# VectorE's warp reordered over half images, with two product buffers and offsets read in eights

### What does this kernel compute?

```python
x = x + warp(x, fside, angle)              # rotation and shift, bilinear, zero outside
x = x + ffn(x, expert)                     # relu(x wi^T + low-rank terms) wo^T + low-rank terms, F = 2048
x = x + pool(x, W1, b1, v, prompt)         # masked softmax over tanh scores, divided by the count
x = x + layernorm(x + adapter(x, lang)) * gamma[lang] + beta[lang]   # the adapter stage
```

### What does the change do?

The warp is cut into steps that are interleaved over half images. A second product buffer lies over storage of the set-up, so that a half's products may be written while the half before is summed. Offsets are loaded straight from `offs` into fresh registers, eight at a time, without the copy to `offs_now`. `add_warp(1)` and all of the next pair's first half of products stand in the same body, in a new order. ScalarE's weights are made after tiles 1, 6, 10 and 13 of a body, where they were made after 5, 8, 11 and 15. On TensorE `up_low(0)` follows `down_low`. ScalarE's sums for the moments write their unused output to `beta_b`. The diff, cut to its core:

```diff
-        unread = experts[:, cuts_now[-1]:cuts_now[-1] + 8 * D].bitcast(fp32).rearrange("p (k n d) -> p k n d", k=2, n=2)
+        prod_b = experts[:, cuts_now[-1]:cuts_now[-1] + 2 * N_PROD].bitcast(fp32)
...
-                def take_offsets(k, w=w, par=1 - q):
...
-                    v.tensor_copy(offs_now[:, :], offs[:, 2 * par + k, :]).then_inc(dve_chain, 1)
...
+                def offsets(half, part, w=w, par=1 - q):
...
+                    window[w, half, part] = [ctx.enter_context(v.register(name)) for name in names]
+                    first = h * HALF + part * CHUNK
+                    v.load(window[w, half, part], offs[0:1, 2 * par + k, first:first + CHUNK])
...
+                def products(half, start, end, w=w):
+
+                    k, h = half // 2, half % 2
                     n = w * 2 + k
+                    buf = 0 if only_buffer else h
+                    into = prods[buf]
...
                         if m == 0:
                             dve.wait_ge(taps_ready, n * 2 + (h + 1))
+                            ge(dve, dve_chain, summed[buf])
+                            if only_buffer or h == 1:
+                                ge(dve, x1_ready, n)
-                        at = v.snap(regs[m], min_val=0, max_val=OFF_MAX)
+                        at = v.snap(window[w, half, m // CHUNK][m % CHUNK], min_val=0, max_val=OFF_MAX, donate=True)
...
-                if warp:
-                    products(0, 0, 16, 24)
                 if ffn:
                     low_i_part()
                 if there(i, 2):
                     centre(i - 2, 1)
...
+                if warp:
+                    offsets(1, 0)
+                    add_column(0, 1)
+                    offsets(1, 1)
+                    products(1, 0, 4)
                 if tail:
-                    for k in range(2):
-                        residual(k)
+                    residual(0)
+                    residual(1)
+                if warp:
+                    offsets(1, 2)
+                    add_column(0, 2)
+                    offsets(1, 3)
...
+                hidden_low(7)
+                if warp:
+                    add_row(3, 2)
+                    if ahead:
+                        products(0, 8, 12, w + 1)
+                    turn_warp(1)
+                    if ahead:
+                        products(0, 12, 14, w + 1)
                     add_warp(1)
-                hidden_low(7)
-                if warp:
                     x1T_low(0)
                 if tail:
                     adapted(1)
+                if ahead:
+                    products(0, 14, 18, w + 1)
                 if warp:
                     x1T_low(1)
                 if tail:
                     centre(c, 0)
                 if ahead:
-                    products(0, 0, 0, 16, w + 1)
+                    products(0, 18, 26, w + 1)
                 if ffn:
                     low_o_part()
+                if ahead:
+                    products(0, 26, HALF, w + 1)
...
-                    hats = {5: (i + 1, 0, 1), 8: (i + 1, 1, 0), 11: (i + 1, 1, 1)}
+                    hats = {1: (i + 1, 0, 1), 6: (i + 1, 1, 0), 10: (i + 1, 1, 1)}
                     if there(i, -2):
-                        hats[15] = (i + 2, 0, 0)
+                        hats[13] = (i + 2, 0, 0)
...
                     for f in range(2):
                         up_main(f)
-                    up_low(0)
                 if tail:
                     down_low()
                 if ffn:
+                    up_low(0)
                     up_low(1)
```

More of the change, by code:

```diff
@@ L37 @@
 HALF = Q // 2
-LOADED = 32
+CHUNK = 8
 TAPS = 3
@@ L104, in build @@
         ewobT = ob_now.rearrange("p (k d) -> p k d", k=2)
-        unread = experts[:, cuts_now[-1]:cuts_now[-1] + 8 * D].bitcast(fp32).rearrange("p (k n d) -> p k n d", k=2, n=2)
+        N_PROD = TAPS * TAPS * D // 2
+        prod_b = experts[:, cuts_now[-1]:cuts_now[-1] + 2 * N_PROD].bitcast(fp32)
         aw1 = sb("aw1", [128, KT, A])
@@ L121, in build @@
         prompt_row = sb("prompt_row", [1, B], i32)
-        N_WIN, N_PROD, N_TAPS = 2 * NG * RUN, TAPS * TAPS * D // 2, 2 * TAPS * D
+        N_WIN, N_TAPS = 2 * NG * RUN, 2 * TAPS * D
         work = sb("work", [128, N_WIN + N_PROD + N_TAPS])
@@ L126, in build @@
         taps = work[:, N_WIN + N_PROD:]
-        warped = prod[:, 0:D]
         warp_sum = sb("warp_sum", [128, D])
@@ L131, in build @@
         offs = sb("offs", [1, SLOTS, Q], i32)
-        offs_now = sb("offs_now", [1, Q], i32)
         gather_now = sb("gather_now", [128, 2, NG], i32)
@@ L831, in _, with signal @@
             evacuate_low(4)
-            regs = [ctx.enter_context(v.register(f"window_offset{n}")) for n in range(LOADED)]
+            window = {}
             tap = taps.rearrange("p (x t j g i) -> p x t j g i", x=2, t=TAPS, g=NG, i=GP)
             tap_rows = taps.rearrange("p (x t m) -> p x t m", x=2, t=TAPS)
-            prods = prod.rearrange("p (a b j g i) -> p a b j g i", a=TAPS, b=TAPS, g=NG, i=GP)
-            by_column_tap = prod.rearrange("p (a b m) -> p a b m", a=TAPS, b=TAPS)
+            prods = [buf.rearrange("p (a b j g i) -> p a b j g i", a=TAPS, b=TAPS, g=NG, i=GP) for buf in (prod, prod_b)]
+            by_column_tap = [buf.rearrange("p (a b m) -> p a b m", a=TAPS, b=TAPS) for buf in (prod, prod_b)]
+            steps_done = [0]
+            summed, turned, made = [0, 0], [0], [0]
+            def signal(ins):
+                steps_done[0] += 1
+                ins.then_inc(dve_chain, 1)
+                return steps_done[0]
             def add_fractions(a, k, h, par):
@@ L856, in body @@
                 ffn, tail, warp = there(i, 0), there(i, 1), there(i, -1)
-                count = [0]
+                only_buffer = isinstance(i, int) and i == -1
+                at_step = {}
                 def link(ins):
-                    count[0] += 1
-                    ins.then_inc(dve_chain, 1)
-                    dve.wait_ge(dve_chain, count[0])
-                def take_offsets(k, w=w, par=1 - q):
-                    dve.wait_ge(pix_in[2 * par + k], (w - par) * 24 + 48)
-                    count[0] += 1
-                    v.tensor_copy(offs_now[:, :], offs[:, 2 * par + k, :]).then_inc(dve_chain, 1)
-                def load_offsets(h, start, end):
-                    v.load(regs[start:end], offs_now[0:1, h * HALF + start:h * HALF + end])
-                def products(k, h, start, end, w=w):
+                    dve.wait_ge(dve_chain, signal(ins))
+                def offsets(half, part, w=w, par=1 - q):
+                    k, h = half // 2, half % 2
+                    if h == 0 and part == 0:
+                        dve.wait_ge(pix_in[2 * par + k], (w - par) * 24 + 48)
+                    names = [f"offset_{w}_{half}_{part * CHUNK + r}" for r in range(CHUNK)]
+                    window[w, half, part] = [ctx.enter_context(v.register(name)) for name in names]
+                    first = h * HALF + part * CHUNK
+                    v.load(window[w, half, part], offs[0:1, 2 * par + k, first:first + CHUNK])
+                def products(half, start, end, w=w):
+                    k, h = half // 2, half % 2
                     n = w * 2 + k
+                    buf = 0 if only_buffer else h
+                    into = prods[buf]
                     if h == 0 and start == 0:
@@ L887, in products @@
                         wx = tap[:, 1, :, h * (GP // 2) + j, :, row].rearrange("p t g -> p g t")
-                        last = v.tensor_tensor(prods[:, :, :, j, :, row].rearrange("p a b g -> p g b a"), seen,
+                        last = v.tensor_tensor(into[:, :, :, j, :, row].rearrange("p a b g -> p g b a"), seen,
                                                wx.unsqueeze(2).broadcast_to([128, NG, TAPS, TAPS]), ALU.mult)
@@ L891, in products @@
                         last.then_inc(win_used, 1)
-                        dve.wait_ge(win_used, n + 1)
                     elif end == HALF:
[L894 to L911, removed]
-                    elif there(i, -2):
[L913 to L919, removed]
@@ new lines, in products, with add_column @@
+                        made[0] = signal(last)
+                def add_column(half, b):
+                    h = half % 2
+                    taps_of = by_column_tap[0 if only_buffer else h]
+                    if b == 1 and h == 1:
+                        dve.wait_ge(win_used, w * 2 + (half // 2 + 1))
+                    elif b == 1:
+                        dve.wait_ge(dve_chain, made[0])
+                    else:
+                        dve.wait_ge(dve_chain, at_step[half])
+                    at_step[half] = signal(v.tensor_tensor(taps_of[:, 0], taps_of[:, 0], taps_of[:, b], ALU.add))
@@ new lines, in weigh_rows, with next_fractions @@
+                def weigh_rows(half):
+                    h = half % 2
+                    total = by_column_tap[0 if only_buffer else h][:, 0]
```

(178 more changed lines are left out.)

### Where does the old version spend its time?

The page is one execution under the profiler, slowest core; times in us unless marked ns, Lnnn a source line. Parts: engine busy times, 40 slices in busy tenths (PEclk is TensorE's granted clock), DMA queues, the critical chain, the costliest instruction groups (busy, mean ns, idle before and its releaser), DMA issues.

```text
span 2104.0 us, 52029 instructions
## 1 busy us (share of the span) xinstructions
PE 1949.2 (93%) x15166; PEld 1301.7 (62%) x15166; DVE 1913.0 (91%) x6474; ACT 997.3 (47%) x2676; POOL 1057.3 (50%) x1066
## 2 busy tenths in 40 slices
PE   5658999999999999999999999999999999999996
PEld 3435666666666666666666666666666666666663
DVE  8888999999999999999999999999999999999942
ACT  2434444454544554554444454544454454454433
POOL 5324654554565555555554554565546555555201
PEclk9879999999999999999999999999999999999998
DMA  9955555665556656555655665565656555654322
GB/s 226 274 147 137 120 138 141 151 161 142 137 137 146 146 137 166 150 142 129 153 139 139 153 160 137 139 140 144 144 140 167 148 136 136 155 135 121 96 79 71
DMA packets 340310, 302.99 MB, mean 144 GB/s; under 512 B 186562, under 2 KB 264460, under 8 KB 339642
## 3 DMA queue, kind: packets, MB, share of 16 engines
q1 hardware_dynamic: 294234, 184.03, 34.4%
q0 software_dynamic: 42624, 109.35, 21.8%
q10 hardware_dynamic: 3168, 6.29, 0.9%
HBM read 273.71 MB, written 65.70 MB: 161 GB/s over the span
## 4 chain that ended last, share of the span: by engine, by line
DVE 60%; PE 22%; issue 12%; DVEq 5%; ACT 1%; DMA 0%; SPq 0%; POOL 0%; ACTq 0%; POOLq 0%
DVE work L888 24%; PE bank L1399 11%; DVE work L902 4%; DVE work L906 4%; DVE work L900 4%; PE bank L1437 3%; DVE work L923 3%; DVEq L884 3%; PE bank L1331 3%; DVE work L846 3%; DVE xs L927 2%; DVE warp_sum L919 2%; DVE x1T L966 2%; DVE hidden_parts L960 2%; DVE warp_sum L915 2%
## 5 line engine op out<-in xcount | busy, mean ns | idle before, releaser
L612 POOL DMA_INDIRECT work<-strips,gather_now x512 | 774.4, 1512 | 159.0 <-issue 136.4
L1399 PE MATMUL bank<-x1T,wiT 128*128 128x256 f16 x6144 | 750.3, 273 | 7.1 <-ACT hidden_parts L1226 7.1
L1437 PE MATMUL bank<-woT,hidden_parts 128*128 128x512 f16 x3072 | 739.8, 380 | 0.0
L888 DVE TENSOR_TENSOR work<-work 128x72 f32<-128x72 f32 x4096 | 682.5, 285 | 13.5 <-ACT work L1117 6.9
L1399 PEld LDWEIGHTS bank<-x1T,wiT 128*128 128x128 f16 x6144 | 596.5, 98 | 146.5 <-issue 38.2
L1224 ACT ACTIVATE hidden<-bank 128x256 f32<-128x256 f32 x512 | 195.9, 383 | 633.0 <-PE bank L1406 473.0
L1437 PEld LDWEIGHTS bank<-woT,hidden_parts 128*128 128x128 f16 x3072 | 280.0, 98 | 288.6 <-issue 1.1
L608 POOL TENSOR_TENSOR gather_now<-group_now,no_offset 128x8 int32<-128x8 int32 x64 | 40.8, 637 | 647.7 <-DVE work L888 635.9
L1226 ACT ACTIVATE hidden_parts<-bank 128x256 f16<-128x256 f32 x512 | 194.3, 379 | 0.0
L960 DVE TENSOR_TENSOR hidden_parts<-hidden,hidden_parts 128x512 f16<-128x512 f32 x256 | 177.4, 693 | 17.2 <-ACT hidden_parts L1226 11.9
L1406 PE MATMUL bank<-low_i,experts 128*128 128x256 f16 x512 | 139.7, 273 | 5.9 <-DVE low_i L942 5.9
(11 more groups left out here) (202 smaller groups left out, 2401.4 us busy)
## 6 DMA issues: line engine op xcount, KB each, us to landing
strips<-in_x_dram SPq DMA_DIRECT2D x64, 532.0 KB
lw<-in_L_cond_W_dram SPq DMA_DIRECT2D x128, 256.0 KB, 3.3
xs<-in_x_dram SPq DMA_DIRECT2D x64, 256.0 KB, 4.1
experts<-ib_dram SPq DMA_DIRECT2D x64, 256.0 KB
gamma_b<-in_L_cond_gamma_dram SPq DMA_DIRECT2D x64, 256.0 KB, 4.6
x<-in_L_cond_beta_dram POOLq DMA_DIRECT2D x64, 256.0 KB, 5.8
out_dram<-y SPq DMA_DIRECT2D x64, 256.0 KB, 2.1
work<-strips,gather_now POOLq DMA_INDIRECT x512
```

The costliest lines, as they stand in the source:

```text
L612: g.indirect_dma_start(out=win[:, k, gi, :], out_offset=None, in_=first_half if isinstance(a, int) and a == 0 else flat, in_offset=bass.In ...
L888: last = v.tensor_tensor(prods[:, :, :, j, :, row].rearrange("p a b g -> p g b a"), seen, wx.unsqueeze(2).broadcast_to([128, NG, TAPS, TAP ...
L1399: t.matmul(b[:, 0:2 * T], wiT[:, ws, m, tile(f)], x1T[:, xs_, m, :], start=(m == 0 and ws + xs_ == 0), stop=False)
L1437: last = t.matmul(down_ps[k][:, :], hidden_parts[:, hs, f % RING, k * T:(k + 1) * T], woT[:, ws, f, :], start=(first and n == 0), stop=False)
```

### How fast was the old version?

| | before |
|---|---|
| time, median of 3 | 2108.83 us (2108.3 to 2109.97) |
| profiled execution | 2105.74 us, span 2104.0 us |
| granted clock of TensorE, mean | 0.983 |
| TensorE busy in the span | 1949.2 us (93%) |
| VectorE busy in the span | 1913.0 us (91%) |
| ScalarE, GpSimd busy | 47%, 50% |
| TensorE and VectorE busy in 1020 to 1080 us | 57.96 and 56.88 of 60 us, clock 1.00 |
| VectorE's products (line 888) | 4096, 682.5 us busy |
| first addition of columns (line 900) | 128 x 947 ns |

### Did it help?

Slower: a run takes 3.0% more time than it did.

The kernel after takes 2171.15 us (median of 4, 2170.63 to 2174.47) beside 2108.73 us before: 62.4 us more, a ratio of 1.0299 with a 95% interval of 1.0287 to 1.0312. The prediction was 2136 us in a range that ended at 2160 us. The direction and the wait behind it were forecast; the size was not.

The account below looks back on a forecast made before the run. The prediction took TensorE to nearly fill each steady pair's period: 2.7 us lost waiting for x2 less 1.8 us won is 0.9 us a pair, 27 us over 30 pairs, giving 2136 us, range 2105 to 2160 us.

Parts of the forecast that it names:

- The direction: Whole kernel: slower, with a chance of 0.72, against 0.22 for faster and 0.06 for the same.
- the waits for x1 (1.65 us) and for the low-rank correction (0.18 us) would go: TensorE, steady pairs: x1 and VectorE's low-rank correction come in time, winning about 1.8 us a pair at most.
- TensorE would wait about 2.7 us for x2: TensorE before its transpose of x2: stands from 1047.82 until x2 near 1050.5, because VectorE's products need ScalarE's late weights.
- a pair would lose 2.7 us at x2 less the 1.8 us won, so 0.9 us: Steady pairs: net loss of 0.9 us each, 27 us over the 30 pairs that have both parts.
- the wait would cost only its own length: TensorE's wait for x2: counted as 2.7 us lost a pair, with no term for a lowered clock.
- The price of the other outcome: Steady pairs: weights in time or TensorE not standing at x2 keeps 1.8 us over 30 pairs; faster had chance 0.22.

### Why the direction was right and the size was wrong

The forecast was 27 us more, 2136 us; measured were 62.4 us more, 2171.2 us. The main cause of the 62.4 us is one wait: ScalarE made the column weights of a pair's second half only after feed-forward tile 1, the second, of the same body; VectorE's first four products of that half stood in front of the residual and waited 3.2 to 3.5 us for those weights in 29 of 30 pairs, and TensorE waited about 2.7 us for x2 in each of the 30. With those weights made at the end of the body before, and every other order left as it was, the kernel took 2074.4 us, 97 us less than with the change as it is and 34 us less than before it.

- That the waits for x1 (1.65 us) and for the low-rank correction (0.18 us) would go: right, both are gone. VectorE's busy time fell from 1913.0 to 1842.0 us. Of this 11 us are the 64 copies of the offsets; most of the rest is overlap, as an addition and independent products behind it start 0.87 us apart, where two dependent operations of 0.96 us stood 0.99 us apart. The Trainium skill, in VectorE: DVE Perf Modes, section "Two Vector instructions with no wait between them", says that a held instruction starts only when every earlier one has finished; the products, which aren't held in its sense, as all their operands start at partition 0, start before the addition's end, in agreement with it.
- That TensorE would wait about 2.7 us for x2, whatever VectorE's speed: right. It waits 2.71 us in most pairs (2.94 to 3.06 in three), and VectorE, though it had time to spare, couldn't shorten it, since the chain runs from TensorE's tiles through ScalarE's four activations to VectorE's products and residual.
- That a pair would lose 2.7 us at x2 less the 1.8 us won, so 0.9 us: this step failed. At full clock a pair went from 60.70 to 62.15 us, 1.45 more. Of the missing 0.55 us, 0.41 are TensorE's low-rank addition of tile 0, which the change put behind the down correction: the wait for ScalarE's first tile, which the prediction had at about 0.2 us and left out of the sum, grew from 0.21 to 0.64 us. With that order put back it was 0.21 us again, and a pair at full clock took 61.74 us. The last 0.14 us aren't placed.
- That the wait would cost only its own length: the sum had no term for the clock, and this failed too. After the wait the granted clock fell to a lower level in 14 of the 30 pairs of the profiled execution (a mean of 0.65 over 4.9 us in one of them). Such a pair took 1.0 to 1.4 us more, up to 1.7 where the wait was longer too, 19 us in all. With matmuls put into the wait no pair fell and the kernel took 15.0 us less. The Trainium skill, in TensorE: Matmul & The Clock Gate, Part 1, has the throttled clock as the default that activity releases; the fall behind an idle stretch, and its absence when the stretch is filled, agree.
- The first body has no term in the sum either. It takes 64.3 us where it took 57.3, 7 us more, at a mean clock of 0.86 beside 0.95 and with a wait of 4.42 us for the low-rank correction. In the trace VectorE stands 4.15 us there while offsets are loaded and then makes all 32 products of the next pair's first half, 5.1 us, before that correction. No run changes this alone: the body ranged from 60.4 to 68.0 us in four other orders, and what makes up the 7 us stays open.

The terms add up: 30 x 1.45 = 43.5, with 19 for the clock and 7 for the first body, is 69.5 us. The two profiled spans lie 2172.8 - 2104.0 = 68.8 us apart; that of after is the slowest execution of its four, with the lowest mean clock, 0.969 beside 0.972 to 0.974.

The price of the other outcome, 2055 us if the weights came in time, was near: the run with early weights took 2074.4 us. It keeps 0.64 us for ScalarE's first tile, where 0.21 stood, and about 0.2 us for x2, which that price left out.

Moving the four products behind the residuals was no cure: with that alone the kernel took 2125.5 us. TensorE no longer waited for x2, but VectorE still stood 1.9 us for the weights, and TensorE then waited 1.4 us for the first mask of the scores, 12 us further on in the pair.

### What carries over to other kernels?

When an engine's work is pulled forward, look up when each of its inputs is made, on the other engines' timelines, and put its producer forward too; an in-order engine passes one late input on to everything queued behind it. Reordering the consumers only moves such a wait. And count a wait on TensorE at more than its length: what follows it may run at a lower clock, and how often can change with a small edit ahead of the wait, here from 14 of 30 pairs to 22.

### What did the runs show of the hardware?

The clock doesn't fall behind each wait of the same length. Of 27 waits of 2.70 or 2.71 us it fell behind 11 when 0.64 us of waiting stood some 1.6 us ahead, and behind 19 when this was 0.21 us; the three longer waits, 2.94 to 3.06 us, lowered it in both kernels. Waits of 1.4 to 1.8 us, in 29 pairs of the kernel with the residuals in front, lowered it in none. The lowered stretch, at a mean of 0.65 over 4.9 us, mixes the two levels, 1.2 and 2.4 GHz. Saving 0.41 us a pair thus won 2.8 us of an expected 13, as more pairs lost clock.

What decides which pair falls wasn't tried. The falls have an order: with the steady pairs counted from 1, those that fell in the kernel after from pair 7 to pair 24 were 9, 12, 14, 17, 20 and 23; with the low-rank addition put back, those spared from pair 12 on were 16, 19, 22, 25 and 28. That speaks for the wait's place in time, beside its length; no run tests it.
